# Relative biases made in an earlier scatter pause, and the head of a wide attention moved into the loop before it

## The edit

The relative biases get a function of their own: table and embedding are loaded when the attention of layer 0 has ended, and the products stand in the experts' stage behind the ranks; the load of the first block waits for them, since the table lies in the same SBUF region. The wide attention's norms go tile by tile into the cross attention's loop, and so do the transposes and the projection of its first tile. Its weights are loaded right behind the first two contexts of the cross attention. Its loops are unrolled, its PSUM banks are numbered anew, and GpSimd's copies of normalised tiles fall away.

```diff
+        def relative_bias(L, emb, loaded_after):
+            emb_sb = sb(f"{L}_emb", [32, HEADS])
+            buckets = work[0:32, 0:SEQ * P].rearrange("p (k n) -> p k n", k=SEQ)
+            halves = [saw[:, 2560:2816].rearrange("p (a k) -> p a k", k=SEQ),
+                      work[:, 5376:5632].rearrange("p (a k) -> p a k", k=SEQ)]
...
+            def sp_load(eng):
+                loaded_after(eng)
+                eng.dma_start(buckets, io["buckets"].rearrange("b (k n) -> b k n", k=SEQ)).then_inc(rel_loaded, 16)
+                eng.dma_start(emb_sb[:], emb).then_inc(rel_loaded, 16)
+            def sp(eng):
+                eng.wait_ge(rel_done, 1)
+            def pe(eng):
+                eng.wait_ge(rel_loaded, 32)
+                for k in range(SEQ):
+                    t = eng.matmul(bank[:, 7, k * HEADS:(k + 1) * HEADS], buckets[:, k], emb_sb[:], start=True, stop=True)
+                t.then_inc(rel_done, 1)
+            def dve(eng):
+                eng.wait_ge(rel_done, 1)
+                for i in range(2):
+                    eng.tensor_copy(halves[i], bank[:, 7, :].rearrange("p (k a i) -> p i a k", i=2, a=8)[:, i])
...
         def experts_top1(...):
+                in_pause["sp"](eng)        # SyncE, ahead of the wait for the scatter
                 eng.wait_ge(scattered, 16 * TILES)
                 load(0, wait=False)
...
                            stop=True).then_inc(ranks_done, 1)
+                in_pause["pe"](eng)
...
                 eng.tensor_scalar(owner[:], owner_f[:], float(E - 1), None, ALU.min).then_inc(owner_ready, 1)
+                in_pause["dve"](eng)
...
         def wide_attention(...):
+            def pool_follow(eng, b):
+                if b == 8:
+                    eng.memset(probsT, 0.0).then_inc(blocks_cleared, 1)
+                if b >= 6 and (b - 6) % 4 == 0:
+                    rstd_of(eng, (b - 6) // 4)
+                if b in (30, 31):
+                    output_bias(eng, b - 30)
+            def pe_follow(eng, b, place):
+                if (b, place) == (30, 1):
+                    transposes(eng, 0)
+                elif (b, place) == (31, 0):
+                    part(eng, 0, 0)
+                elif (b, place) == (31, 1):
+                    part(eng, 0, 1)
+                elif (b, place) == (32, 0):
+                    part(eng, 0, 2)
+                    part(eng, 0, 3)
+                elif (b, place) == (32, 1):
+                    part(eng, 0, 4)
+                    part(eng, 0, 5)
             def pe(eng):
-                eng.wait_ge(w_loaded, 80)
-                banks_free(eng)
-                for k in range(SEQ):
-                    t = eng.matmul(bank[:, 3, k * HEADS:(k + 1) * HEADS], buckets[:, k], emb_sb[:], start=True,
-                                   stop=True)
-                t.then_inc(rel_done, 1)
...
-                transposes(0)
-                project(0, first=True)
-                scores(0, first=True)
-                transposes(1)
+                scores(0)
+                transposes(eng, 1)
                 project(1)
...
-                with eng.Fori(2, TILES - 1) as c:
+                for c in range(2, TILES - 1):
...
+            def act_follow(eng, b):
+                if b == 30:
+                    feats(eng, 0)
+                elif b > 30:
+                    part_to(eng, 0, 2 * (b - 31))
+                    part_to(eng, 0, 2 * (b - 31) + 1)
+            def dve_follow(eng, b):
+                if b >= 5 and (b - 5) % 4 == 0:
+                    statistics(eng, (b - 5) // 4)      # waits for tile c of x, two linked statistics, one add
+                if b == 28:
+                    normalise(eng, 0)
+                elif b == 30:
+                    normalise(eng, 1)                  # the later tiles between the wide attention's softmaxes
...
-        layers += [dict(sp=load_rows), dict(sp=L1f.pop("sp")), L1x, L1a_norm, L1a, dict(pool=L1f.pop("pool_early")), L1f]
+        layers += [dict(sp=load_rows), dict(sp=L1f.pop("sp")), dict(sp=L1x["sp_start"]),
+                   dict(sp=L1a.pop("sp")), dict(L1x, sp=L1x["sp_rest"]), L1a, dict(pool=L1f.pop("pool_early")), L1f]
```

More of the change, by code:

```diff
@@ L273, in sp_weights, with sp_start @@
                     load_weight(eng, i)
-            def sp(eng):
+            def sp_start(eng):
                 load_last(eng)
-                for b in range(SEQS):
-                    load_ctx(eng, b)
+                load_ctx(eng, 0)
+                load_ctx(eng, 1)
             def sp_rest(eng):
@@ L701, in scores_free @@
                 eng.wait_ge(exp_done, since(exp_done) + SEQS)
-            return (dict(sp=sp, sp_rest=sp_rest, sp_weights=sp_weights, load_weight=load_weight, load_last=load_last,
+            return (dict(sp_start=sp_start, sp_rest=sp_rest, sp_weights=sp_weights, load_weight=load_weight, load_last=load_last,
                          load_ctx=load_ctx, pool=pool, pe=pe, act=act, dve=dve), x_after,
@@ L706, in cross_attention @@
                          scores=scores_free))
[L709 to L740, removed]
         def attention_chain(L, x_tile, x_banks, weights_a, weights_f, load_f_after, router, ln2):
@@ L1438, in attention_chain, with experts_top1 @@
                     dict(pool=pool_follow, pe=pe_follow, act=act_follow, dve=dve_follow), after, (normed, bank[:, 6, D:D + TILES * E], routed))
-        def experts_top1(L, tok, made, gate_b, ln2, attended):
+        def experts_top1(L, tok, made, gate_b, ln2, attended, in_pause):
             normed, logits_in, routed = made
@@ L1720, in experts_top1, with wide_attention @@
                     inputs_used, outputs_made)
-        def wide_attention(L, src, emb, before, load_after, banks_free, with_last):
+        def relative_bias(L, emb, loaded_after):
[3 more added lines that the diff above has]
+                      work[:, 5376:5632].rearrange("p (a k) -> p a k", k=SEQ)]
+            rel_loaded = sem(f"{L}_rel_loaded")
+            rel_done = sem(f"{L}_rel_done")
+            def sp_load(eng):
[7 more added lines that the diff above has]
+                for k in range(SEQ):
+                    t = eng.matmul(bank[:, 7, k * HEADS:(k + 1) * HEADS], buckets[:, k], emb_sb[:], start=True,
+                                   stop=True)
+                t.then_inc(rel_done, 1)
[3 more added lines that the diff above has]
+                    eng.tensor_copy(halves[i], bank[:, 7, :].rearrange("p (k a i) -> p i a k", i=2, a=8)[:, i])
+            return dict(sp_load=sp_load, sp=sp, pe=pe, dve=dve), halves
+        def wide_attention(L, rel_bias, x_tile, x_banks, region_free, with_last):
             INNER, WHD = 1024, 64
@@ L1729, in wide_attention @@
             SC = 512
-            (wq, wkv, wo) = carve(big[:, 16384:], [DK * INNER, DK * 2 * INNER, M * D])
+            (wq, wkv, wo, probsT) = carve(big[:, 16384:], [DK * INNER, DK * 2 * INNER, M * D, HEADS * P])
             wq, wkv = (t.rearrange("p (k n) -> p k n", k=DK) for t in (wq, wkv))
             wo = wo.rearrange("p (k n) -> p k n", k=M)
-            buckets = big[0:32, 24576:28672].rearrange("p (k n) -> p k n", k=SEQ)
-            probsT, rel_bias = carve(big[:, 28672:], [HEADS * P, HEADS * SEQ])
             probsT = probsT.rearrange("p (a n) -> p a n", a=HEADS)
-            rel_bias = rel_bias.rearrange("p (a k) -> p a k", k=SEQ)
-            (hN, hT, qT_w, kT_w, v_w, probs, oT) = carve(work, [D, D, INNER, INNER, INNER, HEADS * SEQ, INNER])
+            (h_a, h_b, hT, qT_w, kT_w, v_w, probs, oT) = carve(work, [D, D, D, INNER, INNER, INNER, HEADS * SEQ, INNER])
+            hN = [h_a, h_b]
             hT = hT.rearrange("p (k n) -> p k n", k=DK)
@@ L1741, in wide_attention @@
             row_max, row_sum, inv_sum = (t[:, 0:HEADS] for t in softmax_rows)
-            emb_sb = sb(f"{L}_emb", [32, HEADS])
             w_loaded = sem(f"{L}_w_loaded")
+            norm_chain = sem(f"{L}_norm_chain")
+            var_ready = sem(f"{L}_var_ready")
+            rstd_ready = sem(f"{L}_rstd_ready")
             bias_added = sem(f"{L}_bias_added")
             blocks_cleared = sem(f"{L}_blocks_cleared")
-            rel_done = sem(f"{L}_rel_done")
-            rel_ready = sem(f"{L}_rel_ready")
             hN_ready = sem(f"{L}_hN_ready")
@@ L1763, in wide_attention @@
             x_done = sem(f"{L}_x_done")
[L1765 to L1768, removed]
+            bank_s = [bank[:, i, 0:D] for i in range(2)]
+            bank_oT = bank[:, 2:4, :].rearrange("p a (m n) -> p (a m) n", n=P)
+            bank_part = [bank[:, 4 + i, :] for i in range(2)]
@@ L1769, in wide_attention, with bank_nT @@
             bank_out = bank[:, 7, 0:D]
+            def bank_nT(c):
+                return bank[:, 6 if c else 4, 0:D].rearrange("p (k n) -> p k n", k=DK)
             PARTS = 6
[L1773 to L1778, removed]
             def sp(eng):
-                load_after(eng)
+                region_free(eng)
```

(235 more changed lines are left out.)

## The computation

```python
x = x + _L0_ffn_ref(_layernorm(x), ...)             # ends with 8 experts, top 1
x = x + _L1_xattn_ref(_layernorm(x), ctx, ctx, ...) # 32 queries on 257 keys, 16 heads of 16
x = x + _L1_attn_ref(_layernorm(x), ...)            # wide attention:

q = (x @ Wq).reshape(b, n, 16, 64).transpose(0, 2, 1, 3)   # Wq 256x1024
k, v = jnp.split(x @ Wkv, 2, axis=-1)                      # Wkv 256x2048, k and v to heads too
dots = jnp.einsum('bhid,bhjd->bhij', q, k) * 64 ** -0.5
dots = dots + rel_emb[bucket(j - i)].transpose(2, 0, 1)[None]   # the relative biases
out = jnp.einsum('bhij,bhjd->bhid', softmax(dots), v)
return out.transpose(0, 2, 1, 3).reshape(b, n, 1024) @ Wo + bo
```

## Where the time went without the edit

| | |
|---|---|
| median of 3 runs | 1234.98 us |
| lowest and highest | 1228.65 and 1235.08 us |
| the profiled execution: its own time, and its span | 1234.86 us, 1232.8 us |
| busy: TensorE, its weight loads | 86%, 67% |
| busy: VectorE, ScalarE, GpSimd | 51%, 38%, 19% |
| chain that ended last | TensorE 71%, issue 7%, VectorE 7%, DMA 5%, GpSimd 4%, ScalarE 4% |

### Profiler output for the unedited kernel

One profiled execution on the slowest core, in us unless ns is written; L12 is line 12 of the kernel. 1 busy time (PEld: TensorE's weight loads), 2 busy tenths in 40 slices (PEclk: granted clock), 3 DMA queues, 4 the chain that ended last, 5 costly groups with the idle time before them and its releaser, 6 DMA issues.

```text
span 1232.8 us, 33246 instructions
## 1 busy us (share of the span) xinstructions
PE 1059.9 (86%) x13752; PEld 828.7 (67%) x13753; DVE 629.9 (51%) x1287; ACT 466.9 (38%) x1348; POOL 235.8 (19%) x514
## 2 busy tenths in 40 slices
PE   7999999978888469997899999988999957644993
PEld 5777777667766336665577777767887846534993
DVE  3777777645667423232577777653343354542441
ACT  2555555555656311111355555531232223330110
POOL 2211111131121210001221111103000020043544
PEclk9999999998988779999899999977999988665997
DMA  7111111099102111012111111247000025002222
GB/s 200 37 44 36 37 44 37 19 243 378 46 4 69 48 43 34 26 43 79 39 49 36 45 36 36 59 153 261 2 2 0 0 91 185 3 14 83 46 47 26
DMA packets 56465, 82.61 MB, mean 67 GB/s; under 512 B 9476, under 2 KB 38047, under 8 KB 56048
## 3 DMA queue, kind: packets, MB, share of 16 engines
q1 hardware_dynamic: 49760, 69.20, 18.5%
q0 software_dynamic: 6576, 11.54, 3.9%
HBM read 69.19 MB, written 13.44 MB: 67 GB/s over the span
## 4 chain that ended last, share of the span: by engine, by line
PE 71%; issue 7%; DVE 7%; DMA 5%; POOL 4%; ACT 4%; POOLq 0%; DVEq 0%; SPq 0%; ACTq 0%
PE bank L404 10%; PE bank L416 9%; PE bank L440 5%; PE bank L1829 5%; PE bank L1566 5%; PE bank L1584 4%; PE bank L476 4%; DMA out<-work,L1m_token 4%; PE bank L430 3%; PE bank L471 3%; PE bank L1834 2%; POOL out L2503 2%; PE bank L1866 2%; PE bank L997 1%; PE bank L453 1%
## 5 line engine op out<-in xcount | busy, mean ns | idle before, releaser
L549 ACT ACTIVATE big<-bank,softmax_max 128x257 f32<-128x257 f32 x256 | 120.0, 481 | 106.4 <-DVE softmax_max L632 106.4
L404 PE MATMUL bank<-big,xw 128*128 128x256 f32 x512 | 141.2, 400 | 1.1 <-DMA big<-in_ctxT 1.1
L416 PE MATMUL bank<-xw,big 128*128 128x256 f32 x512 | 121.4, 380 | 0.0
L638 DVE COPY big<-bank 128x512 f32<-128x512 f32 x128 | 88.5, 691 | 49.0 <-PE bank L440 48.9
L404 PEld LDWEIGHTS bank<-big,xw 128*128 128x128 f32 x512 | 89.6, 194 | 33.0 <-issue 24.0
L416 PEld LDWEIGHTS bank<-xw,big 128*128 128x128 f32 x512 | 93.0, 191 | 10.9
L325 POOL TENSOR_TENSOR big<-big,consts 128x32 f32<-128x32 f32 x64 | 18.3, 286 | 368.0 <-DVE big L653 368.0
L440 PE MATMUL bank<-consts,big 128*128 128x128 f32 x512 | 81.4, 282 | 3.8 <-DVE big L638 3.6
L440 PEld LDWEIGHTS bank<-consts,big 128*128 128x128 f32 x512 | 59.0, 142 | 31.3 <-DVE big L638 23.8
L653 DVE TENSOR_TENSOR big<-big,softmax_inverse 128x1028 f32<-128x1028 f32 x64 | 78.7, 1229 | 2.2
L632 DVE TENSOR_REDUCE softmax_max<-bank 128x4 f32<-128x1028 f32 x64 | 78.0, 1219 | 2.1 <-PE bank L430 2.1
(11 more groups left out here) (324 smaller groups left out, 1989.0 us busy)
## 6 DMA issues: line engine op xcount, KB each, us to landing
big<-in_ctxT SPq DMA_DIRECT2D x64, 257.0 KB, 2.8
big<-in_L_ffn_w SPq DMA_DIRECT2D x16, 1024.0 KB, 18.3
big<-in_L_ffn_w1T SPq DMA_DIRECT2D x8, 1024.0 KB, 13.4
big<-in_L_ffn_w2T SPq DMA_DIRECT2D x8, 1024.0 KB, 12.6
work<-row_slots SPq DMA_DIRECT2D x16, 162.5 KB, 2.4
row_slots<-zeros POOLq DMA_DIRECT2D x2, 1280.0 KB, 18.7
big<-in_L_attn_Wkv SPq DMA_DIRECT2D x1, 2048.0 KB, 11.5
scratch_in<-zeros POOLq DMA_DIRECT2D x2, 960.0 KB, 8.4
```

The lines of the kernel that those rows point to most:

```text
L404: t = eng.matmul(bank_k[:, m], wk[:, k, m * P:(m + 1) * P], ctxT[b % 2][:, k, 0:2 * P], start=k == 0, stop=k == DK - 1)
L416: t = eng.matmul(bank_v[:, c], ctxT[b % 2][:, k, c * P:(c + 1) * P], wv[:, k], start=k == 0, stop=k == DK - 1)
L549: t = eng.activation(probs[b % 2][:, r], bank_s[:, r], ACT.Exp, bias=neg_max[:, b % 2, r:r + 1], accum_out=row_sum[:, b % 2, r:r + 1])
L638: eng.tensor_copy(probsT[:, c], bank_pT).then_inc(pT_ready, 1)
```

## Timing with the edit

Run time went down by 1.4%.

The changed kernel takes 1214.25 us (median of 4 runs, 1213.26 to 1218.52) against 1233.3 us before (4 runs, 1228.65 to 1235.08): a ratio of 0.9858, 95% interval 0.9819 to 0.9897. The forecast was 1,211 us with 1,202 to 1,222. The profiled execution took 1215.03 us, with a span of 1213.4.

What follows compares the result with a forecast made beforehand. TensorE was taken to bound the kernel on both sides of the seam; -28.5 + 6.6 - 3 - 1.9 - 1.5 + 1 + 3 = -24.3 us gave 1,211 us, range 1,202 to 1,222.

Steps and rivals of the forecast that it cites:

- The biases fit into the scatter pause and cost nothing there: Scatter pause, TensorE idle for 16.93 us: the 13.80 us of biases fit if the table has landed; counted as nothing.
- 28.5 us go away behind the loop: Seam behind the cross attention's loop: of 32.0 us, only scores, two transposes and a copy remain, about 3.5 us.
- The first projection gives back 6.6 us in the loop, less 3 us by a clock that stays up: Last two iterations: projection costs 10.6 us, gaps take some 4, so 6.6 come back; upper clock level wins 3.
- The norms' statistics cost about 1 us in the loop: Cross attention's loop: eight sets of statistics on VectorE add about 1 us.
- Weights delay the gather by about 3 us: First cross-attention tile: weights filling the DMA rings at 359 GB/s move during the gather of experts' rows; about 3 us lost.
- The second projection falls from 9.04 towards 7.14 us: Second tile's projection behind the loop: would fall from 9.04 towards 7.14 us, a gain of 1.9 us.
- The unrolled loop of the wide attention's middle tiles gives 1 or 2 us: Wide attention's unrolled loop: may give 1 or 2 us; entered in the sum as 1.5.

## Afterwards

### Why the prediction was right in sum, and where single terms missed

The kernel became 19 us faster because two pieces of TensorE work were taken off the seam between the cross attention and the wide attention: the relative biases went into the pause in which the experts of layer 0 wait for their scattered rows, and the first tile's projection into the last iterations of the cross attention's loop, where TensorE had waited between products. The whole stretch, from the last scores of the loop to the third projection of the wide attention, shrank by 25.5 us (68.5 to 43.1). With the relative biases alone put back at the seam it grew by 13.3 us; with the first tile's projection alone put back, by 10.7 us. In each of the two, 1.1 us are a slower second projection (10.18 and 10.17 us against 9.04). The 1.5 us left over include the norms and how the parts act on each other; they were not measured apart.

That the norms moved into the loop as well is a condition of this gain, which the forecast did not name. In the kernel before, they ran beside the biases; the first transposes need GpSimd's copy of the first normalised tile, which was there at 835.48 us, while the biases ended at 842.97:

```profile
834.96 0.52 POOL L1791 COPY work<-featT 128x256 f32<-128x256 f32 x1 [0.51 <-DVE featT L734]
```

Without the norms' move, taking the biases away would have brought about 7.5 us; this is an estimate from these two times, and no run puts the norms alone back.

*The biases fit into the scatter pause and cost nothing there: right.* They took 13.83 us in a pause of some 17, and the first block was read back 15.3 us behind the start of the last rank product, before and after. The margin was 0.9 us: the products ended at 436.17 us, the scatter landed at 437.10.

*28.5 us go away behind the loop: right in size.* It was 28.2 us: the second projection starts 4.49 us behind the last output product, not 32.67. What is left is 4.49 us, not the 3.5 that scores, transposes and a copy were to take: it holds 2.91 us in which TensorE waits for ScalarE, and these were not counted. That the forecast took the old stretch from the first bias product on (32.0 us), not from the end of the output product, offset most of the difference.

*The first projection gives back 6.6 us in the loop, less 3 us by a clock that stays up: right.* The tail grew by 2.7 us for 3.6 forecast. TensorE's idle time in it fell from 5.1 to 1.1 us, and the loop's own work there took 6.6 us instead of 10.4 (17.17 us busy, less 10.59 of the projection's parts). With the projection taken out of the loop again, the tail was back at 15.5 us and its last output product at 2.07 instead of 1.17 us; the granted clock there fell to 0.50, and stands at 1.00 with it. The filling pays twice here: it hides work and it keeps the rest at full speed.

*The norms' statistics cost about 1 us in the loop: mis-sized, it was nothing.* From the first to the last scores the loop took 222.6 us before and 222.5 after.

*Weights delay the gather by about 3 us: right in kind, too small.* It was 4.2 us: 3.3 on the gather (2.80 to 6.12 us) and 0.9 on the query projection behind it, which ran at the lower clock (1.16 to 2.08 us, at 0.53) after TensorE had been idle for 4.45 us instead of 1.23. With the three weights queued behind later contexts the gather took 2.80 us again, and the loop lost only 0.5 us to them. The Trainium skill, "DMA: Bandwidth & Descriptors", section "Queues, rings and completion order", states that each DMA engine takes turns between the queues that have work for it, a packet at a time. By that rule a gather on GpSimd's queue is stretched by a bulk load on SyncE's; the trace agrees, with 6.12 against 2.80 us. The 359 GB/s that the forecast gave for these weights belong to another load: SyncE issues the next experts' weights at 829.05 us in the kernel before.

```profile
798.58 0.47 SPq L1785 DMA_DIRECT2D big<-in_L_attn_Wkv  x1
...
829.05 13.36 SPq L2467 DMA_DIRECT2D big<-in_L_ffn_w1T  x8
```

With the wide weights and the one-hot table in the queue, 804 to 812 us, the rate was 348 to 414 GB/s, so the rate was near all the same.

*The second projection falls from 9.04 towards 7.14 us: this step failed.* It took 9.04 us again, though the clock stood at 1.00 until 839 us. It fell to 0.50 within the projection, behind 2.91 us of idle time on TensorE: ScalarE had the copy of the second tile's features queued behind an exponential that waited for VectorE's softmax. With the order of these two turned, the start came 2.4 us earlier and the projection took 7.41 us. Yet with the order as it was and only the weights moved, it took 7.41 us as well, behind the same pause. So the pause alone does not decide it; what does is open. The Trainium skill, "TensorE: Matmul & The Clock Gate", section "What's actually happening", says of a kernel's start that the number of products at the lower clock is run-variable, since the chip's look at activity is free-running and does not begin with the kernel. If this holds behind a pause too, it would fit the two traces, 9.04 and 7.41 us for the same stretch, but one profile of each does not prove it.

*The unrolled loop of the wide attention's middle tiles gives 1 or 2 us: mis-sized.* A middle tile takes 18.42 us instead of 18.50, so five of them gave 0.4.

*Nothing was counted behind the wide attention, and 2.3 us were lost there.* The narrow attention took 3.6 us longer from its last group of transposes to its output projection (65.8 against 62.2 us), at nearly the same granted clock (0.76 against 0.77). In four variants of the changed kernel, each with one part put back or moved ahead of this code, that stretch took 60.1 to 65.7 us, and the time from the third projection to the end varied between 348.1 and 353.2 us; 351.3 and 353.6 lie in or at the edge of that spread, so the loss is not shown to be an effect of the change. Equally, the code ahead of the experts' last write, which is nearly the same in all six kernels, takes 569.4 to 575.2 us.

*The sum.* The terms were to give 24.3 us, and the two spans differ by 19.4. Of the 4.9 us missing, 3.8 lie behind the third projection (1.5 gained in the forecast, 2.3 lost) and 1.9 in the second projection. That the misses of the other terms offset one another to within 1 us is luck.

### What to carry to other kernels

Look for work at a seam that depends on nothing ahead of it and for a stretch in which its engine waits on a DMA; moving it was worth nearly its whole time here, once what stood beside it had moved too. Filling the tail of a pipelined loop also kept TensorE's clock up here (1.00 instead of 0.50) for the work already in it. Before a bulk load is moved earlier, look for a small transfer on the critical path at its new place: four megabytes there cost 4.2 us, and the same load in the middle of the loop cost 0.5. After the move, look at the in-order queue of the engine that hands over the next operand; a copy behind an exponential cost 2.4 us here.

### What was unexpected in the hardware

The 32 products of the relative biases (64 records, 13.83 us in the pause and 11.88 us at the seam) ran with TensorE's records busy end to end, and the granted clock stood at the lower of its two levels, 1.2 GHz, all the same: 0.50 from 424 to 436 us in the pause, and 0.50 from 836 to 845 us when they were put back at the seam, where it had been 1.00 (2.4 GHz) up to 834 us. The projection's parts in the tail of the changed kernel ran at 1.00 throughout. What makes the difference no run here shows. A window of the pause in the changed kernel (start and end, length, busy us of PE, PEld, DVE, ACT and POOL, clock, DMA share, GB/s):

```profile
428.00:432.00 4.00, 4.00 (x21) 4.00 (x20) 0.00 (x0) 0.00 (x0) 2.92 (x4) 0.50 0.28 98
```
